# Attention values as traded 64-row halves of two heads, projections in bursts of four, query swap on VectorE

## The chip, the cores and the metric

The kernel runs on the eight cores of one Trainium2 chip. Each core works alone on two of the sixteen sequences. The time is the device time of the slowest core, in microseconds (us). Every core has five engines with a queue of its own: TensorE (PE in the profile, its weight loads PEld), VectorE (DVE), ScalarE (ACT), GpSimd (POOL) and SyncE (SP), which here only issues DMAs. An engine waits for another by a semaphore.

## The reference, cut to what matters

One layer of four residual stages: softmax attention with a rotary embedding, a feed-forward stage whose expert is picked by a router, causal linear attention, and the feed-forward stage again. The change is in the first:

```
q = rope(layernorm(x) @ Wq.T + bq); k = rope(layernorm(x) @ Wk.T + bk)   # 16 heads of 64
v = layernorm(x) @ Wv.T + bv
rope: out[2i] = x[2i]*cos - x[2i+1]*sin;  out[2i+1] = x[2i]*sin + x[2i+1]*cos
x = x + (softmax(q k.T / 32) @ v) @ Wo.T        # over 2048 keys, no mask
```

## The kernel before

**Layout.** One sequence has 2048 tokens and 1024 features. Keys and queries lie feature by token in bfloat16: one 128-row chunk holds two heads of 64 rows each, so eight chunks (head pairs). Values lie token by feature, with a column block of ones beside each head, so that the value product yields the sums of the softmax too.

**The attention loop** (`pe_attn_a`) runs for each sequence over 4 query groups of 512 tokens (`qg`), 8 head pairs (`hp`, also `r`), and 16 key tiles of 128 tokens (`kc`): 512 steps. A head pair with its 16 steps is called a *pass* here; there are 32 passes in a sequence and 64 in all. In step i TensorE waits until ScalarE has finished the exponentials of step i (semaphore `ex`), and then does:

1. `scores(i + 2)`, line 936: two matmuls with 64 rows of contraction, one for each head. One takes rows 0 to 63 of the array and the other rows 64 to 127, each into its own half of the score buffer `wide[i % 2]`. There are only two such buffers, so step i + 2 overwrites what ScalarE has just read.
2. `between(i)`: one matmul, with all 128 rows, of a threaded projection. In key tiles 0 to 7 it belongs to the query projection of the next group (line 956, bank 6), if there is one; in key tiles 8 to 15 to the output projection of the group before (line 856, bank 7), if there is one. So group 0 has query matmuls only, groups 1 and 2 have both, group 3 has output matmuls only. In key tile 12 a further matmul with a permutation (line 962) makes the pairwise swap of the new query chunk that the rotary embedding needs. In group 3 `pe_early_flip` transposes a tile for the next stage, in key tile 4.
3. `values(i - 1)`, line 946: two matmuls with all 128 rows, one for each head, into banks 4 and 5, which gather over the 16 key tiles.

**ScalarE** (line 1599) takes one 128 by 1024 exponential for each step, from `wide` to one of four buffers of `e_sb`. It waits for the scores (`st`) and for the values of four steps ago (`pv`).

**VectorE** (`dve_attn_a`) copies banks 4 and 5 out at the end of a pass (`evict`, line 1327, semaphore `nev`), adds the output projection to the residual (line 1281), normalizes (lines 1332 to 1339), takes the query chunk out of bank 6 (line 1365), and multiplies the swapped chunk by the sine (line 1264) and adds the cosine product (line 1268) that GpSimd has made (line 462). TensorE's first value matmuls of a pass wait for `nev`; in this kernel they come in the step of key tile 2, behind that step's scores.

Each engine's order of work is written out by hand in its function. Nothing reorders it.

Of the kernel before, what the change touches and what calls it, by code (L numbers as in the profile page):

```python
# [18 lines left out]
NT = S // 128  # L19
# [86 lines left out]
class Table:  # L106
# [24 lines left out]
def emit(nc, T):  # L131
# [219 lines left out]
    def pool_init(g):  # L351
# [534 lines left out]
    def pe_attn_a(t, n, s):  # L886
# [53 lines left out]
        def values(i):  # L940

            qg, hp, kc = place_of(i)
            for hh in range(2):
                if kc == 0 and i > 0:
                    t.wait_ge(sm["nev"], V("nev", (s, i // 16 - 1, hh)))
                ins = t.matmul(half[4 + hh], v_sb[:, kc, hp, hh * 64:hh * 64 + 128], e_sb[:, i % 4, hh * 512:(hh + 1) * 512],  # L946
                               start=(kc == 0), stop=(kc == NT - 1))
            ins.then_inc(sm["pv"], N("pv", (s, i)))

        def between(i):  # L950

            qg, r, kc = place_of(i)
            if kc < 8 and qg + 1 < NG:
                if kc == 0 and not (qg == 0 and r == 0):
                    t.wait_ge(sm["rope"], V("rope", (before_chunk((s, "q", qg + 1, r), 1), "t2")))
                ins = t.matmul(half[6], w_q[:, kc, r * 128:(r + 1) * 128], slot_x(s, qg + 1)[:, kc, :],  # L956
                               start=(kc == 0), stop=(kc == NCH - 1))
                if kc == 7:
                    ins.then_inc(sm["qmm"], N("qmm", (s, "q", qg + 1, r)))
            if kc == 12 and qg + 1 < NG:  # L960
                t.wait_ge(sm["qev"], V("qev", (s, "q", qg + 1, r)))
                t.matmul(half[6], psw[:], raw[:, r % 2, :], start=True, stop=True
                         ).then_inc(sm["qpm"], N("qpm", (s, "q", qg + 1, r)))
            if kc == 4 and qg == NG - 1 and r > 0:
                if r > 1 and (s == 0 or r < 5):
                    t.wait_ge(sm["trd"], V("trd", (n, 1, r - 2) if s == 0 else (1, r - 2)))
                else:
                    t.wait_ge(sm["rope"], V("rope", ((s, "q", NG - 1, NCH - 1), "t2")))
                if s == 0 or r < 5:
                    pe_early_flip(t, (n, 1, r - 1) if s == 0 else (1, r - 1))  # L970
            if kc >= 8 and qg > 0:
                cc = kc - 8
                if r == 0:
                    t.wait_ge(sm["nrm"], V("nrm", (s, (qg - 1) * 8 + cc)))
                    if cc == 0:
                        for hf in range(2):
                            t.wait_ge(sm[f"wo{hf}"], V(f"wo{hf}", n))
                if cc == 0 and not (qg == 1 and r == 0):
                    u = (qg - 1) * 8 + r - 1
                    t.wait_ge(sm["res"], V("res", (n, s, u // 2, u % 2)))  # L980
                ins = pe_out_mm(t, s, qg - 1, r, cc, 7)
                if kc == 15:
                    ins.then_inc(sm["om"], N("om", (n, s, (qg - 1) * 4 + r // 2, r % 2)))
# [307 lines left out]
    def dve_attn_a(v, n, s):  # L1291
# [49 lines left out]

        for i in range(NG * NCH + 1):
            qg, r = i // 8, i % 8
            if i > 0:
# [13 lines left out]
            if qg + 1 < NG:  # L1358
                key = (s, "q", qg + 1, r)
                v.wait_ge(sm["qmm"], V("qmm", key))  # L1360
                if i == 0 and s == 0:
                    v.wait_ge(sm["bq"], V("bq", n))
                prev = before_chunk(key, 2)
                v.wait_ge(sm["pt1"], V("pt1", prev))
                v.tensor_scalar(raw[:, r % 2, :], half[6], bq_c[:, r:r + 1], None, ALU.add  # L1365
                                ).then_inc(sm["qev"], N("qev", key))
                dve_rotate(v, key, "qpm", 6, slot_q(s, qg + 1)[:, r, :])
# [447 lines left out]
```

## Time and profile before

| | us |
|---|---|
| median of 3 runs (lowest, highest) | 3295.37 (3292.43, 3330.89) |
| the profiled execution | 3300.17 |
| its span on the slowest core, core 7 | 3298.6 |
| spans of the eight cores | 3250.9 to 3298.6 |
| TensorE busy | 3110.6 (94%) |
| ScalarE busy | 1750.7 (53%) |
| VectorE busy | 1456.2 (44%) |
| GpSimd busy | 725.7 (22%) |
| exponentials of the attention, 1024 on ScalarE | 1020.4 |

The busy shares are of the whole span. The two attention loops take about a third of it, from 207.7 to about 765 us and from about 957 to 1523 us, and in them ScalarE is busy nearly all the time, as TensorE is. Matmuls overlap with the next one, so that a row's duration is longer than the time that it adds; the distance between starts tells that.

### The profile page before, as it was taken

How to read it: one execution, taken by the hardware profiler on the slowest of the kernel's cores; microseconds unless marked ns; L12 is line 12 of the kernel's file. 1: busy time of each engine (PE TensorE's matmuls, PEld its weight loads, DVE VectorE, ACT ScalarE, POOL GpSimd, SP SyncE). 2: the span in 40 equal slices, each digit the busy share in tenths (PEclk: the TensorE clock that was granted, in tenths of full speed). 3: DMA queues.
4: the chain of work that ended last, by engine and by line, in shares of the span. 5: the costliest groups of instructions: out<-in, count | busy, mean ns of one | idle time of the engine just before them, and what ended most of it. 6: DMA issues, size and time to landing. Idle time of an engine off the chain costs nothing.

```text
span 3298.6 us, 48272 instructions; the slowest of 8 cores (3250.9 to 3298.6 us)
## 1 busy us (share of the span) xinstructions
PE 3110.6 (94%) x16066; PEld 1281.5 (39%) x16066; DVE 1456.2 (44%) x2180; ACT 1750.7 (53%) x2001; POOL 725.7 (22%) x838
## 2 busy tenths in 40 slices
PE   4899999997899999989999999999999989999999
PEld 2332222223432222223444444445544544444444
DVE  4735554565735545553322223156666543222222
ACT  4349999993439999985323222245545442232321
POOL 5500000001500000011322311133232432224111
PEclk9999999998999999999999999999999999999999
DMA  9200010124010001144443622511221545424111
GB/s 192 48 1 1 14 39 26 39 71 131 27 26 1 14 26 39 46 84 122 116 103 77 124 62 75 117 52 62 80 71 52 114 73 147 84 75 99 52 52 52
DMA packets 78990, 221.33 MB, mean 67 GB/s; under 512 B 13152, under 2 KB 17312, under 8 KB 78368
## 3 DMA queue, kind: packets, MB, share of 16 engines
q1 hardware_dynamic: 53824, 163.13, 15.0%
q0 software_dynamic: 24928, 55.11, 11.1%
q8 instruction: 139, 2.28, 0.3%
q14 instruction: 99, 0.81, 0.1%
HBM read 204.06 MB, written 69.21 MB: 83 GB/s over the span
## 4 chain that ended last, share of the span: by engine, by line
PE 75%; DVE 7%; ACT 7%; issue 5%; another core or an unknown queue 2%; DMA 2%; POOL 1%; DVEq 0%; ACTq 0%; SPq 0%; POOLq 0%
PE wide L1021 13%; PE wide L1042 13%; PE bank L946 11%; PE wide L936 7%; PE bank L1070 7%; PE wide L1091 6%; ACT e_sb L1599 5%; PE bank L1194 3%; PE bank L856 3%; PE bank L956 3%; PE bank L878 3%; PE bank L776 2%; DVE pv_x L1327 1%; PE bank L1091 1%
## 5 line engine op out<-in xcount | busy, mean ns | idle before, releaser
L1599 ACT ACTIVATE e_sb<-wide 128x1024 bf16<-128x1024 f32 x1024 | 1020.4, 1026 | 93.0 <-PE bank L946 36.6
L946 PE MATMUL bank<-e_sb,v_sb 128*128 128x512 bf16 x2048 | 619.9, 381 | 13.3 <-DVE pv_x L1327 9.9
L1021 PE MATMUL wide<-f_xnT,w1s 128*128 128x512 bf16 x2048 | 450.0, 381 | 9.7 <-ACT h_sb L1605 6.1
L1042 PE MATMUL wide<-h_sb,w2s 128*128 128x512 bf16 x2048 | 452.6, 379 | 0.0
L1605 ACT ACTIVATE h_sb<-wide,b1f 128x512 bf16<-128x512 f32 x256 | 175.5, 687 | 489.5 <-PE wide L1021 478.2
L936 PE MATMUL wide<-ring,k_sb 64*128 64x512 bf16 x2048 | 400.3, 387 | 23.5 <-ACT e_sb L1599 22.5
L462 POOL TENSOR_TENSOR rt<-raw,cos_t 128x512 bf16<-128x512 bf16 x128 | 146.7, 1151 | 863.2 <-DVE raw L1365 818.9
L1021 PEld LDWEIGHTS wide<-f_xnT,w1s 128*128 128x128 bf16 x2048 | 200.7, 98 | 253.7 <-issue 15.1
L1042 PEld LDWEIGHTS wide<-h_sb,w2s 128*128 128x128 bf16 x2048 | 198.7, 98 | 229.9
L936 PEld LDWEIGHTS wide<-ring,k_sb 64*128 64x128 bf16 x2048 | 102.1, 93 | 448.9 <-issue 448.9
L1632 ACT ACTIVATE rs_sb<-wide,b2f 128x512 bf16<-128x512 f32 x128 | 87.8, 687 | 334.9 <-PE wide L1042 305.1
L946 PEld LDWEIGHTS bank<-e_sb,v_sb 128*128 128x128 bf16 x2048 | 183.0, 98 | 190.6 <-issue 91.8
L1070 PE MATMUL bank<-wof,rs_sb 128*128 128x512 bf16 x1024 | 232.1, 387 | 17.5 <-DVE f_xt L1449 8.5
L399 POOL TENSOR_SCALAR rn<-mv 128x1 f32<-128x1 f32 x128 | 29.1, 227 | 879.8 <-DVE mv L1240 878.5
L1412 DVE COPY f_xnT<-bank 128x1024 bf16<-128x1024 bf16 x56 | 38.7, 692 | 414.5 <-PE bank L776 350.4
L1335 DVE RECIPROCAL pv_s<-pv_s 128x512 f32<-128x512 f32 x64 | 214.6, 3353 | 6.9 <-DVE pv_s L1333 0.5
L856 PE MATMUL bank<-a_wo,ring 128*128 128x512 bf16 x512 | 183.0, 397 | 10.6 <-DVE a_xt L1281 6.6
L1449 DVE SCALAR_TENSOR_TENSOR f_xt<-bank,f_xt 128x512 f32<-128x512 f32 x128 | 88.4, 692 | 216.4 <-PE bank L1070 203.8
L1327 DVE COPY pv_x<-bank 128x512 f32<-128x512 f32 x128 | 82.5, 687 | 218.5 <-PE bank L946 218.5
L529 POOL TENSOR_TENSOR f_xt<-f_xt,bo_bc 128x1024 f32<-128x1024 f32 x64 | 148.2, 2343 | 47.3 <-DVE r L1431 46.6
L1070 PEld LDWEIGHTS bank<-wof,rs_sb 128*128 128x128 bf16 x1024 | 101.0, 99 | 141.8 <-issue 30.1
L1684 ACT CAST af<-bank 128x512 bf16<-128x512 f32 x62 | 36.6, 590 | 213.8 <-PE bank L1110 213.8
(249 smaller groups left out, 3615.0 us busy)
## 6 DMA issues: line engine op xcount, KB each, us to landing
f_xt<-xs SPq DMA_DIRECT2D x64, 512.0 KB, 4.2
a_xt<-xin SPq DMA_DIRECT2D x48, 512.0 KB, 4.9
xs<-f_xt SPq DMA_DIRECT2D x32, 512.0 KB
b_xt<-xs SPq DMA_DIRECT2D x32, 512.0 KB, 3.6
xs<-b_xt SPq DMA_DIRECT2D x32, 512.0 KB
yout<-f_xt SPq DMA_DIRECT2D x32, 512.0 KB
xs<-a_xt SPq DMA_DIRECT2D x28, 512.0 KB
a_xe<-xin SPq DMA_DIRECT2D x16, 512.0 KB, 9.3
```

The source lines that it names most:

```text
L462: g.tensor_tensor(rt1[:, c % 2, :], raw[:, c % 2, :], cos_t[:, g_ * 512:(g_ + 1) * 512], ALU.mult).then_inc(sm["pt1"], N("pt1", key))
L529: g.tensor_add(f.xt[:, k % 8, :], f.xt[:, k % 8, :], f.bo[:]).then_inc(sm["padd"], N("padd", (n, k)))
L856: return t.matmul(half[bk], slot_q(s, qg)[:, cc, tl * 128:(tl + 1) * 128], w_o[:, cc, hf * 512:(hf + 1) * 512], start=(cc == 0), stop=(cc ...
L936: ins = t.matmul(wide[i % 2][:, hh, :], k_sb[r, hp, kc * 128:(kc + 1) * 128], slot_q(s, qg)[r, hp, :], start=True, stop=True)
L946: ins = t.matmul(half[4 + hh], v_sb[:, kc, hp, hh * 64:hh * 64 + 128], e_sb[:, i % 4, hh * 512:(hh + 1) * 512], start=(kc == 0), stop=(kc ...
L1021: ins = t.matmul(half[fc % 2], f.w1[s][:, c, fc * 128:(fc + 1) * 128], f.xnT[G % 2][:, c, :], start=(c == 0), stop=(c == NCH - 1))
L1042: ins = t.matmul(half[2 + jc % 2], f.w2[s][fc // 8][:, fc % 8, jc * 128:(jc + 1) * 128], f.h[:, fc, :], start=(fc == 0), stop=(fc == NFC - 1))
L1070: ins = t.matmul(half[4 + hf], f.rs[:, jc, tl * 128:(tl + 1) * 128], f.wo[:, jc, hf * 512:(hf + 1) * 512], start=(jc == 0), stop=(jc == NC ...
L1091: ins = t.matmul(half[b0 + hf], b_xnT[:, j % 2, cc, :], w[:, cc, hf * 512:(hf + 1) * 512], start=(cc == 0), stop=(cc == NCH - 1))
L1335: v.reciprocal(pv_s[:], pv_s[:]).then_inc(sm["nrm"], N("nrm"))
L1599: a.activation(e_sb[:, i % 4, :], wide[i % 2][:].rearrange("p a b -> p (a b)"), AF.Exp, scale=INV_SCALE_A).then_inc(sm["ex"], N("ex", (s, i)))
L1605: a.activation(F_[n].h[:, fc, :], half[fc % 2], AF.Gelu, bias=b1f[:, s, fc:fc + 1]).then_inc(sm["hev"], N("hev", (n, G, fc)))
```

## The change

TensorE: the value product of a step is cut into two halves of 64 key rows. `value_halves(i, rg)` issues one matmul with 64 rows for each of the two heads, on opposite halves of the array: the first head on rows `rows2[rg]`, the second on the other rows. The second call, with the other `rg`, trades the halves, so that after both each head has seen all 128 keys. Both halves of a head go into the same bank; the second call therefore waits for a new semaphore `pvh`, which the first call raises when it has finished. The first halves of step i - 1 are issued ahead of the wait for `ex` of step i, the second halves behind `scores(i + 2)` and `between(i)`. In key tile 15 both first halves (of steps 14 and 15) come behind the wait and ahead of the scores, and no value matmul is left for key tile 0. `turn` changes sides after each step.

`between` now issues the projections in bursts of four matmuls: the query projection in key tiles 2 and 6, the output projection in key tiles 9 and 12. The number of projection matmuls is the same.

The permutation matmul for groups 1 to 3 is gone. VectorE makes the swap with a `stream_shuffle` within 32 rows, and its sign now sits in the sine table; so the selection matrix that spreads the table has a second version, and `psw` (still used for keys and the first query group) has lost its minus sign. VectorE's order is new: query chunk out of the bank, residual, eviction, rotation, and then normalization.

```diff
         for b in range(NG):
-            s4 = sels[:, b, :].rearrange("p (h i two) -> p h i two", h=2, two=2)
-            g.affine_select(out=s4, in_=s4, compare_op=ALU.not_equal, fill=1.0, base=-32 * b,
-                            pattern=[[0, 2], [-1, 32], [0, 2]], channel_multiplier=1)
+            for k in range(2):
+                for two in range(2):
+                    s4 = sels[:, k, b, :].rearrange("p (h i two) -> p h i two", h=2, two=2)[:, :, :, two]
+                    g.affine_select(out=s4, in_=s4, compare_op=ALU.not_equal,
+                                    fill=-1.0 if (k, two) == (1, 0) else 1.0, base=-32 * b,
+                                    pattern=[[0, 2], [-1, 32]], channel_multiplier=1)
...
+        def value_halves(i, rg):
+
+            hp, kc = i // 16 % 8, i % 16
+            if rg != turn[0]:
+                t.wait_ge(sm["pvh"], last("pvh"))
             for hh in range(2):
-                if kc == 0 and i > 0:
+                if kc == 0 and i > 0 and rg == turn[0]:
                     t.wait_ge(sm["nev"], V("nev", (s, i // 16 - 1, hh)))
-                ins = t.matmul(half[4 + hh], v_sb[:, kc, hp, hh * 64:hh * 64 + 128], e_sb[:, i % 4, hh * 512:(hh + 1) * 512],
-                               start=(kc == 0), stop=(kc == NT - 1))
+                r = rows2[hh ^ rg]
+                ins = t.matmul(half[4 + hh], v_sb[r, kc, hp, hh * 64:hh * 64 + 128],
+                               e_sb[r, i % 4, hh * 512:(hh + 1) * 512],
+                               start=(kc == 0 and rg == turn[0]), stop=(kc == NT - 1 and rg != turn[0]))
+            if rg != turn[0]:
+                ins.then_inc(sm["pv"], N("pv", (s, i)))
+            else:
+                ins.then_inc(sm["pvh"], N("pvh"))
...
+        def between(i):
+
+            qg, r, kc = place_of(i)
+            if kc == 4 and qg == NG - 1 and r > 0 and (s == 0 or r < 5):
+                early_flip(qg, r)
+            if kc in (2, 6) and qg + 1 < NG:
+                query_burst(qg, r, range(kc - 2, kc + 2))
+            if kc in (9, 12) and qg > 0:
+                out_burst(qg, r, range(0, 4) if kc == 9 else range(4, 8))
...
         for i in range(n_st):
+            kc = i % 16
+            done = ([] if kc == 0 else [i - 1]) + ([i] if kc == 15 else [])
+            if kc < 15:
+                for j in done if i + 2 < n_st else ():
+                    value_halves(j, turn[0])
             t.wait_ge(sm["ex"], V("ex", (s, i)))
+            if kc == 15:
+                for j in done if i + 2 < n_st else ():
+                    value_halves(j, turn[0])
             if i + 2 < n_st:
                 scores(i + 2)
-            if i % 16 == 2:
-                values(i - 2)
-            between(i)
-            if i > 0 and i % 16 != 1:
-                values(i - 1)
-        values(n_st - 1)
+                between(i)
+                for j in done:
+                    value_halves(j, 1 - turn[0])
+                if done:
+                    turn[0] = 1 - turn[0]
...
+        v.wait_ge(sm["qev"], V("qev", key))
+        v.stream_shuffle(rt2[:, c % 2, :], raw[:, c % 2, :], PAIRS).then_inc(sm["shf"], N("shf", key))
+        v.wait_ge(sm["shf"], last("shf"))
+        v.tensor_tensor(rt2[:, c % 2, :], rt2[:, c % 2, :], sin_t[:, g_ * 512:(g_ + 1) * 512], ALU.mult
+                        ).then_inc(sm["rope"], N("rope", (key, "t2")))
```

TensorE's queue in a pass of group 1, in the kernel before, over key tiles 12 to 14. `wide<-ring,k_sb` are the scores, `bank<-e_sb,v_sb` the values, `a_wo` the output projection, `psw` the query swap.

```order
L936 MATMUL wide<-ring_0_65,k_sb 128x512 x2
L856 MATMUL bank<-a_wo,ring_4_69 128x512
L946 MATMUL bank<-e_sb,v_sb 128x512 x2
L936 MATMUL wide<-ring_0_65,k_sb 128x512 x2
L962 MATMUL bank<-raw,psw 128x512
L856 MATMUL bank<-a_wo,ring_4_69 128x512
L946 MATMUL bank<-e_sb,v_sb 128x512 x2
L936 MATMUL wide<-ring_0_65,k_sb 128x512 x2
L856 MATMUL bank<-a_wo,ring_4_69 128x512
L946 MATMUL bank<-e_sb,v_sb 128x512 x2
```

The same queue in the changed kernel, over key tiles 6 to 9 of such a pass (`L955` are the value halves; x4 is the second halves of one step and the first halves of the next):

```order
L940 MATMUL wide<-ring_0_65,k_sb 128x512 x2
L982 MATMUL bank<-ring_2_67,a_wq 128x512 x4
L955 MATMUL bank<-e_sb,v_sb 128x512 x4
L940 MATMUL wide<-ring_0_65,k_sb 128x512 x2
L955 MATMUL bank<-e_sb,v_sb 128x512 x4
L940 MATMUL wide<-ring_0_65,k_sb 128x512 x2
L955 MATMUL bank<-e_sb,v_sb 128x512 x4
L940 MATMUL wide<-ring_0_65,k_sb 128x512 x2
L860 MATMUL bank<-a_wo,ring_4_69 128x512 x4
L955 MATMUL bank<-e_sb,v_sb 128x512 x4
```

Each step had one whole matmul between scores and values; now most steps have none, and a burst step has four between one step's scores and the next one's.

VectorE's queue of one pass of group 1, before:

```order
L1327 COPY pv_x<-bank 128x512 x2
L1281 TENSOR_TENSOR a_xt<-a_xt,bank 128x512
L1332 COPY pv_s<-pv_x 64x512
L1333 COPY pv_s<-pv_x 64x512
L1335 RECIPROCAL pv_s<-pv_s 128x512
L1339 TENSOR_TENSOR ring_0_65<-pv_x,pv_s 64x512 x2
L1365 TENSOR_SCALAR raw<-bank,bq_c 128x512
L1264 TENSOR_TENSOR rt_79<-bank,sin_t 128x512
L1268 TENSOR_TENSOR ring_1_66<-rt_78,rt_79 128x512
```

And in the changed kernel:

```order
L1403 TENSOR_SCALAR raw<-bank,bq_c 128x512
L1335 TENSOR_TENSOR a_xt<-a_xt,bank 128x512
L1381 COPY pv_x<-bank 128x512 x2
L1316 STREAM_SHUFFLE rt_79<-raw 128x512
L1318 TENSOR_TENSOR rt_79<-rt_79,sin_t 128x512
L1322 TENSOR_TENSOR ring_1_66<-rt_78,rt_79 128x512
L1386 COPY pv_s<-pv_x 64x512
L1387 COPY pv_s<-pv_x 64x512
L1389 RECIPROCAL pv_s<-pv_s 128x512
L1393 TENSOR_TENSOR ring_0_65<-pv_x,pv_s 64x512 x2
```

The query chunk and the residual moved ahead of the eviction `pv_x<-bank`, and the rotation stands between eviction and normalization.

## Rows read from the trace of the kernel before

**Rows 1.** Span and mean granted TensorE clock of two of the eight cores.

```profile
core 0: 3254.5 us, clock 0.993
...
core 7: 3298.6 us, clock 0.986
```

**Rows 2.** Timeline of VectorE: start, duration, what; evictions ending passes, both sequences.

```profile
229.16 1.29 DVE L1327 COPY pv_x<-bank 128x512 f32<-128x512 f32 x2 [2.85 <-PE bank L946]
...
343.78 1.29 DVE L1327 COPY pv_x<-bank 128x512 f32<-128x512 f32 x2 [2.92 <-PE bank L946]
...
630.60 1.29 DVE L1327 COPY pv_x<-bank 128x512 f32<-128x512 f32 x2 [3.52 <-PE bank L946]
...
747.88 1.29 DVE L1327 COPY pv_x<-bank 128x512 f32<-128x512 f32 x2 [2.28 <-PE bank L946]
...
1091.47 1.29 DVE L1327 COPY pv_x<-bank 128x512 f32<-128x512 f32 x2 [2.92 <-PE bank L946]
...
1377.92 1.29 DVE L1327 COPY pv_x<-bank 128x512 f32<-128x512 f32 x2 [3.51 <-PE bank L946]
```

**Rows 3.** Timeline of TensorE, steps of a pass with a projection matmul each.

```profile
399.93 0.39 PE L936 MATMUL wide<-ring,k_sb 64*128 64x512 bf16 x2
400.25 0.39 PE L956 MATMUL bank<-ring,a_wq 128*128 128x512 bf16 x1
400.48 0.59 PE L946 MATMUL bank<-e_sb,v_sb 128*128 128x512 bf16 x2
401.00 0.39 PE L936 MATMUL wide<-ring,k_sb 64*128 64x512 bf16 x2
```

**Rows 4.** The same of steps without one, and ScalarE's exponentials beside them.

```profile
652.09 3.77 ACT L1599 ACTIVATE e_sb<-wide 128x1024 bf16<-128x1024 f32 x4 [0.17 <-PE wide L936]
...
652.41 0.39 PE L936 MATMUL wide<-ring,k_sb 64*128 64x512 bf16 x2
652.73 0.60 PE L946 MATMUL bank<-e_sb,v_sb 128*128 128x512 bf16 x2
653.27 0.39 PE L936 MATMUL wide<-ring,k_sb 64*128 64x512 bf16 x2
```

**Rows 5.** Timeline at the loop's start: first scores, first exponentials, the answer.

```profile
207.73 0.60 PE L936 MATMUL wide<-ring,k_sb 64*128 64x512 bf16 x4
...
209.50 3.81 ACT L1599 ACTIVATE e_sb<-wide 128x1024 bf16<-128x1024 f32 x4
...
210.67 0.39 PE L936 MATMUL wide<-ring,k_sb 64*128 64x512 bf16 x2 [2.33 <-ACT e_sb L1599]
...
211.58 0.61 PE L936 MATMUL wide<-ring,k_sb 64*128 64x512 bf16 x2 [0.20 <-ACT e_sb L1599]
...
215.28 0.39 PE L936 MATMUL wide<-ring,k_sb 64*128 64x512 bf16 x2
...
215.82 1.02 ACT L1599 ACTIVATE e_sb<-wide 128x1024 bf16<-128x1024 f32 x1 [0.46 <-PE wide L936]
```

**Rows 6.** Timeline at a pass's end: last values, eviction, first values of the next.

```profile
310.31 0.59 PE L946 MATMUL bank<-e_sb,v_sb 128*128 128x512 bf16 x2
...
311.08 1.29 DVE L1327 COPY pv_x<-bank 128x512 f32<-128x512 f32 x2 [2.92 <-PE bank L946]
...
311.92 0.39 PE L946 MATMUL bank<-e_sb,v_sb 128*128 128x512 bf16 x1
312.52 0.38 PE L946 MATMUL bank<-e_sb,v_sb 128*128 128x512 bf16 x1 [0.21 <-DVE pv_x L1327]
...
312.99 1.02 ACT L1599 ACTIVATE e_sb<-wide 128x1024 bf16<-128x1024 f32 x1 [0.58 <-PE bank L946]
```

**Rows 7.** Timeline of TensorE at an early transpose in group 3.

```profile
650.24 0.39 PE L936 MATMUL wide<-ring,k_sb 64*128 64x512 bf16 x2
650.56 0.62 PE L776 MATMUL bank<-ident,a_xn 128*128 128x128 bf16 x8
651.02 0.59 PE L946 MATMUL bank<-e_sb,v_sb 128*128 128x512 bf16 x2
```

**Rows 8.** Timeline of GpSimd in the kernel's first microseconds.

```profile
1.37 0.52 POOL L355 MEMSET t_sels<- 128x512 bf16 x1
...
2.38 0.27 POOL L361 TENSOR_SCALAR_AFFINE_SELECT psw<-psw 128x64 bf16<-128x64 bf16 x1
...
2.89 2.73 POOL L370 TENSOR_SCALAR_AFFINE_SELECT t_sels<-t_sels 128x128 bf16<-128x128 bf16 x4
5.55 4.38 POOL L372 MEMSET v_sb<- 128x5120 bf16 x1
```

**Rows 9.** Stages: us, busy us of each engine (instructions), clock: groups 1 and 2.

```profile
345.00:632.00 287.00, 281.90 (x1295) 81.58 (x1294) 148.78 (x177) 261.22 (x257) 18.44 (x16) 1.00 0.08 26
```

**Rows 10.** Groups by line, us 207 to 768: shapes, count, busy us, mean ns.

```profile
L1268 DVE TENSOR_TENSOR ring<-rt,rt 128x512 bf16<-128x512 bf16 x24 | 10.2, 426 | 4.1 <-DVE rt L1264 4.1
```

**Rows 11.** Timeline of TensorE behind the last eviction of the first sequence.

```profile
764.25 2.96 PE L878 MATMUL bank<-a_wv,ring 128*128 128x512 bf16 x13 [1.01 <-DVE pv_x L1327]
```

More of the change, by code:

```diff
@@ L54 @@
     "pt1",
+    "shf",
     "rope",
@@ L850, in pe_tables @@
                 t.wait_ge(sm["sin"], V("sin", i - 2))
-            t.matmul(half[4 + i % 2], sels[:, i // 2, :], tcs[:, i % 2, :], start=True, stop=True
+            t.matmul(half[4 + i % 2], sels[:, i % 2, i // 2, :], tcs[:, i % 2, :], start=True, stop=True
                      ).then_inc(sm["frq"], N("frq", i))
@@ new lines, in values_whole, with early_flip @@
+        def values_whole(i):
+            hp, kc = i // 16 % 8, i % 16
+            for hh in range(2):
+                ins = t.matmul(half[4 + hh], v_sb[:, kc, hp, hh * 64:hh * 64 + 128],
+                               e_sb[:, i % 4, hh * 512:(hh + 1) * 512], start=False, stop=(kc == NT - 1))
+            ins.then_inc(sm["pv"], N("pv", (s, i)))
+        def early_flip(qg, r):
+            if r > 1:
+                t.wait_ge(sm["trd"], V("trd", (n, 1, r - 2) if s == 0 else (1, r - 2)))
+            else:
+                t.wait_ge(sm["qev"], V("qev", (s, "q", NG - 1, NCH - 1)))
+            pe_early_flip(t, (n, 1, r - 1) if s == 0 else (1, r - 1))
@@ new lines, in query_burst, with out_burst @@
+        def query_burst(qg, r, ccs):
+            if ccs[0] == 0 and not (qg == 0 and r == 0):
+                t.wait_ge(sm["qev"], V("qev", before_chunk((s, "q", qg + 1, r), 1)))
+            for cc in ccs:
+                ins = t.matmul(half[6], w_q[:, cc, r * 128:(r + 1) * 128], slot_x(s, qg + 1)[:, cc, :],
+                               start=(cc == 0), stop=(cc == NCH - 1))
+            if cc == NCH - 1:
+                ins.then_inc(sm["qmm"], N("qmm", (s, "q", qg + 1, r)))
+        def out_burst(qg, r, ccs):
+            if ccs[0] == 0:
+                if qg == 1 and r == 0:
+                    for hf in range(2):
+                        t.wait_ge(sm[f"wo{hf}"], V(f"wo{hf}", n))
+                else:
+                    u = (qg - 1) * 8 + r - 1
+                    t.wait_ge(sm["res"], V("res", (n, s, u // 2, u % 2)))
+            for cc in ccs:
+                if r == 0:
+                    t.wait_ge(sm["nrm"], V("nrm", (s, (qg - 1) * 8 + cc)))
+                ins = pe_out_mm(t, s, qg - 1, r, cc, 7)
+            if cc == NCH - 1:
+                ins.then_inc(sm["om"], N("om", (n, s, (qg - 1) * 4 + r // 2, r % 2)))
@@ L950, in between @@
         def between(i):
             qg, r, kc = place_of(i)
[L953 to L983, printed above, removed]
+            if kc == 4 and qg == NG - 1 and r > 0 and (s == 0 or r < 5):
+                early_flip(qg, r)
@@ L989, in pe_attn_a @@
         t.wait_ge(sm["ones"], V("ones", s))
+        turn = [0]
         for i in range(n_st):
+            kc = i % 16
[3 more added lines that the diff above has]
+                    value_halves(j, turn[0])
             t.wait_ge(sm["ex"], V("ex", (s, i)))
+            if kc == 15:
+                for j in done if i + 2 < n_st else ():
+                    value_halves(j, turn[0])
             if i + 2 < n_st:
                 scores(i + 2)
-            if i % 16 == 2:
-                values(i - 2)
-            between(i)
-            if i > 0 and i % 16 != 1:
-                values(i - 1)
-        values(n_st - 1)
+                between(i)
[3 more added lines that the diff above has]
+                    turn[0] = 1 - turn[0]
+            else:
+                between(i)
+                for j in done:
+                    values_whole(j)
     def f_flip(t, n, k):
@@ L1268, in dve_rotate, with dve_rotate_own @@
         v.tensor_tensor(dst, rt1[:, c % 2, :], rt2[:, c % 2, :], ALU.add).then_inc(sm["rope"], N("rope", key))
+    PAIRS = [i ^ 1 for i in range(32)]
+    def dve_rotate_own(v, key, dst):
+        s, kind, g_, c = key
+        v.wait_ge(sm["qev"], V("qev", key))
[3 more added lines that the diff above has]
+                        ).then_inc(sm["rope"], N("rope", (key, "t2")))
+        v.wait_ge(sm["rope"], last("rope"))
+        v.wait_ge(sm["pt1"], V("pt1", key))
+        v.tensor_tensor(dst, rt1[:, c % 2, :], rt2[:, c % 2, :], ALU.add).then_inc(sm["rope"], N("rope", key))
     def dve_last_out(v, s, u):
@@ L1340, in normalize, with query @@
             ins.then_inc(sm["nrm"], N("nrm", (s, i)))
+        def query(i):
+            key = (s, "q", i // 8 + 1, i % 8)
+            v.wait_ge(sm["qmm"], V("qmm", key))
+            if i == 0 and s == 0:
+                v.wait_ge(sm["bq"], V("bq", n))
+            prev = before_chunk(key, 2)
+            v.wait_ge(sm["pt1"], V("pt1", prev))
+            v.tensor_scalar(raw[:, i % 2, :], half[6], bq_c[:, i % 8:i % 8 + 1], None, ALU.add
+                            ).then_inc(sm["qev"], N("qev", key))
         for i in range(NG * NCH + 1):
@@ L1357, in dve_attn_a @@
                 dve_early(v, (1, r), (1, r - 1) if r > 0 else (n, 1, NT - 1), "ldp", (1, "pre", r))
[L1358 to L1367, printed above, removed]
     def dve_router(v, n, s, part, bk):
```

18 lines of the change are left out of this document (11 added, 7 removed).

## The prediction

> **What bounds the kernel now.** I first read the span of each core: core 7 is the slowest, core 0 is 44 us shorter [rows 1]. Everything below is on core 7, whose profiled execution took 3300.17 us, 4.8 above the median of 3295.37. The change touches the attention loops and the first microseconds only, so the timelines of these stretches come next.
>
> The evictions mark the ends of passes. Their distances are (343.78 - 229.16)/7 = 16.37 us in query group 0, (630.60 - 343.78)/16 = 17.93 in groups 1 and 2 (17.90 in the second sequence), and (747.88 - 630.60)/7 = 16.75 in group 3 [rows 2]. With two sequences that is 16, 32 and 16 passes.
>
> Within a pass of groups 1 and 2 TensorE sets the pace: scores, a projection matmul 0.32 later, values 0.23 later, and the next scores 0.52 later, 1.07 in all [rows 3]. A step without a projection takes 0.86 [rows 4]. What four units cost in a plain stream can be told from the first four score matmuls: two pairs in 0.60, of which the last lasts 0.38, so a pair of 64-row matmuls adds 0.22 [rows 5] (I use 0.225), as one whole matmul adds 0.22 [rows 3]. So going from the pair to a whole matmul costs 0.32 - 0.225 = 0.1 extra. Going back costs as much: of the 0.52 from the first value matmul to the next scores the first takes 0.21 (a pair of them 0.59, the last 0.38), which leaves 0.31 for the second. Two such turns a step are 0.2 us.
>
> ScalarE comes close behind. Four exponentials in a row took 3.77, the last about 1.02, so its pitch is (3.77 - 1.02)/3 = 0.91 when nothing holds it [rows 4]: 14.56 for a pass of 16. That is the floor of the loop.
>
> The third thing to see is a loop between the two. An exponential that starts at 209.50 lets the scores of the step after next start at 210.67: 1.17. From scores at 215.28 to their exponential at 215.82 is 0.54 [rows 5]. Together 1.71, against two pitches of ScalarE, 1.82. Scores may thus come only 0.11 us late before ScalarE stands still, since there are two score buffers.
>
> **The change, part by part.**
>
> *Ordinary steps.* One score pair and two value pairs, all of 64 rows: 3 x 0.225 = 0.675 and no turn. The second halves also wait for the first ones to end: 0.39 after their start [rows 3] and a release. That release isn't in the trace; between engines it is 0.15 (exponential ending at 210.52, scores at 210.67 [rows 5]), within one at least 0. I take 0.15, so 0.54 in all. Even then a step is below 0.91, and ScalarE paces it. TensorE idles there, which costs nothing. Twelve or more of a pass's 16 steps are such.
>
> *Burst steps.* The four matmuls stand between the scores of step i + 2 and those of step i + 3. Scores 0.32, three further matmuls 0.65, the turn back 0.31, two value pairs 0.45: 1.73 until the next scores. ScalarE wants them after 0.91, or 1.02 with the slack. So each burst stops it for 0.71 us. The next score buffer is free only by then, so nothing is made up later. In groups 1 and 2 there are four bursts in a pass, in groups 0 and 3 two; 192 in all.
>
> The Trainium skill, TensorEngine Tiling (Array Packing), Key Properties, says that a change of tiling mode drains TensorE. The 0.32 against 0.225 agrees. Counting drains alone, this edit would be a gain; that count is the first rival.
>
> *A pass's end.* Times from the start E of the exponential of key tile 15. The first halves of steps 14 and 15 start at 1.17 and 1.395, only then the scores, at 1.62; their exponential at 2.16 instead of 1.82: 0.34 lost. The second halves wait until 1.395 + 0.54 = 1.935; the last pair starts at 2.16 and ends at 2.55. VectorE starts 0.18 after values end (310.90 to 311.08) and copies for 1.29, and the matmul follows 0.15 later (312.37 to 312.52) [rows 6]: 2.73, 4.02, 4.17. This matmul is the first half of key tile 0, and it now stands *ahead* of the scores of step kc 1. In the kernel before, the scores were ahead of it. Scores at 4.39, exponential at 4.93 where 4 x 0.91 + 0.34 = 3.98 were due: 0.95 lost. The burst of key tile 2 then falls into a late stretch: second halves at 4.71, scores 5.16, the next ones 6.89, exponential 7.43 for 6.75: 0.68, not 0.71.
>
> *Early transposes* (group 3, key tile 4): 0.32 and 0.46 [rows 7], a turn of 0.1, two pairs 0.45: 1.33, so 0.31 lost.
>
> *The query swap.* A matmul of 0.22 goes in 48 passes. VectorE gets a shuffle of 128x512 bf16, not in the trace: nearest are the bf16 sum, 0.43 [rows 10], and twice the long 32-bit copy, 1.29 [rows 6]; I take 0.7. VectorE was busy 148.8 of 287 us [rows 9], so either is free, and its new order has the query chunk and the residual done before the eviction is due. If VectorE were late there, TensorE would stand with it; it has some 8 us to spare. GpSimd's cosine product keeps its place.
>
> *Start.* GpSimd spends 2.73 on four selections of the table and 0.27 on a small one [rows 8]. Now sixteen of 128x64: between 16 x 0.19 = 3.0 (the distance of the small ones) and 16 x 0.68 = 10.9. I take 0.27 each, as the row nearest in size: 4.3, and 0.5 for the larger memset. The work behind waits for it: +2 us, at worst +9.
>
> **The sum.** A pass of groups 1 and 2: 14.56 + 0.34 + 0.95 + 0.68 + 3 x 0.71 = 18.66. Group 0: 14.56 + 0.34 + 0.95 + 0.68 + 0.71 = 17.24. Group 3: 14.56 + 0.34 + 0.95 + 2 x 0.71 + 0.31 = 17.58. The same rules for the kernel before give 16 x 1.075 + 0.22 (swap) + 0.38 (values at 312.52, not 0.22 after 311.92) = 17.80 for 17.93 measured; short by 0.1, which I add: 18.76, 17.34, 17.68. Against rows 2: 32 x 0.84 = 27, 16 x 0.97 = 15.5, 16 x 0.93 = 15, together 57 us, and 2 at the start. 3300.2 + 59 = 3359 profiled, **3355** for the median: 1.8% slower.
>
> **The rivals.** A comparison of this kernel can tell about 2% (66 us) from no change.
>
> *Faster: bursts hide behind ScalarE.* TensorE's work in a pass of groups 1 and 2 is 16 x 0.675 + 4 x 1.055 = 15.0, below today's 17.9; in groups 0 and 3 ScalarE's 14.56 would bound. That is 29 + 93 + 35 = 157 us less. With the pass's end kept (1.29 x 64 = 83) it comes to +2 - 157 + 83 = -72, 3223. For it: three turns in four are gone, and TensorE was 94% busy. Against it: the slack of 0.11 [rows 5]. It decides at a distance between scores of 1.02 in a burst step. 0.12.
>
> *Half the burst loss.* The scores behind a burst come up to 0.35 earlier than priced (turns that overlap the 64-row pairs, a shorter release): 192 x 0.35 = 67 less, 3288. The prices are all from rows, but none shows a burst. 0.15.
>
> *Halves that don't run side by side.* The scores' pairs do (two starts in one row, 0.39 [rows 3]), but no row shows it for accumulating matmuls that trade banks. Serial, a step takes 0.225 + 0.86 = 1.09, a pass 20 to 22.5: about +280 us, 3575. The same matmul count in rows then costs double, and the change would not do what it says. 0.05.
>
> The Trainium skill, TensorE: Matmul & The Clock Gate, Why this matters for your kernels, says that a matmul with few rows takes as long as a whole one and that the gain lies in tiles that run at once. By that rule the halves save no TensorE time even side by side.
>
> *The clock falls at passes' ends.* After 2.33 us of standing still, matmuls went to 0.61 for some 3.7 us [rows 5], the 1.2 GHz level. After 1.01 us they didn't [rows 11]. At the new pass's end TensorE stands 0.8 and 0.2 us (2.76 to 3.6, 3.95 to 4.17 above). If the clock fell each time, 3.7 us at half speed would cost some 1.2 a pass, 77 us: 3432. 0.06.
>
> The Trainium skill's page TensorE: Matmul & The Clock Gate, Part 1, has an idle TensorE fall back to half its clock; the 0.61 agrees.
>
> **How the numbers follow.** My forecast gets the remaining 0.62; its own range is 3325 to 3385, by the release (64 x 0.15 = 10 down), the start (7 up) and 0.3 a pass (19) either way. About a third of it lies above 3361. Faster by over 2%: 0.12 and 0.01 of luck, 0.13. Within 2%: 0.41 + 0.14 = 0.55. Slower: 0.21 + 0.05 + 0.06 = 0.32. The range takes in the half loss and some of the clock case and leaves the others out: 3280 to 3405.
>
> **What would show it.** Right: exponentials at 0.91 in ordinary steps; scores 1.7 apart across a burst, with ScalarE idle 0.7 behind each; scores of key tile 1 held by the eviction; evictions 18.8, 17.3 and 17.7 apart; halves starting in pairs. Wrong: ScalarE idle less than 0.4 behind a burst, evictions under 17 us apart, matmuls of 0.6, or VectorE late at an eviction.

## The result and the profile after

The changed kernel took 3359.98 us in the median of ten runs, the kernel before 3305.12 in ten. In some executions the cores of one die run at a lower granted clock and take some per cent longer; the medians hold them, the ratios here leave them out. The ratio is 1.0154 with a 95% interval of 1.0105 to 1.0204: slower by 1.5%, where 1.8% was forecast. The profiled execution took 3341.05 us.

The spans of the slowest core and of core 0, to be read against [rows 1]:

```profile
core 0: 3293.7 us, clock 0.995
...
core 5: 3339.5 us, clock 0.988
```

The page's groups of the attention loop (busy us, mean ns, then the idle time ahead of them and what ended it):

```profile
L1658 ACT ACTIVATE e_sb<-wide 128x1024 bf16<-128x1024 f32 x1024 | 974.9, 1029 | 188.0 <-PE wide L940 177.1
L955 PE MATMUL bank<-e_sb,v_sb 64*128 64x512 bf16 x4072 | 654.9, 379 | 86.6 <-DVE pv_x L1381 63.2
```

ScalarE stood idle for 188 us ahead of its exponentials, 177 of them for scores. In the kernel before it was 93. TensorE now waits 63 us for the evictions ahead of its value matmuls; before it was 10.

The evictions (VectorE's timeline, to be read against [rows 2]):

```profile
229.97 1.29 DVE L1381 COPY pv_x<-bank 128x512 f32<-128x512 f32 x2 [8.05 <-PE bank L955]
...
350.71 1.29 DVE L1381 COPY pv_x<-bank 128x512 f32<-128x512 f32 x2 [7.58 <-PE bank L955]
...
649.10 1.29 DVE L1381 COPY pv_x<-bank 128x512 f32<-128x512 f32 x2 [2.83 <-PE bank L955]
...
772.25 1.29 DVE L1381 COPY pv_x<-bank 128x512 f32<-128x512 f32 x2 [1.30 <-PE bank L955]
```

A pass is (350.71 - 229.97)/7 = 17.25 us in group 0, (649.10 - 350.71)/16 = 18.65 in groups 1 and 2, (772.25 - 649.10)/7 = 17.59 in group 3, against 16.37, 17.93 and 16.75. Each of these evictions waited for TensorE's values: VectorE was not late.

Around a burst (timelines of TensorE and ScalarE; the two rows of ScalarE are the stops at two bursts of one pass):

```profile
454.26 0.39 PE L940 MATMUL wide<-ring,k_sb 64*128 64x512 bf16 x2
454.58 1.04 PE L860 MATMUL bank<-a_wo,ring 128*128 128x512 bf16 x4
455.55 0.61 PE L955 MATMUL bank<-e_sb,v_sb 64*128 64x512 bf16 x4
455.99 0.38 PE L940 MATMUL wide<-ring,k_sb 64*128 64x512 bf16 x2
...
453.09 2.85 ACT L1658 ACTIVATE e_sb<-wide 128x1024 bf16<-128x1024 f32 x3 [0.59 <-PE wide L940]
456.53 2.85 ACT L1658 ACTIVATE e_sb<-wide 128x1024 bf16<-128x1024 f32 x3 [0.59 <-PE wide L940]
```

Scores at 454.26 and 455.99: 1.73 apart across the burst. The exponential that needs the later ones starts at 456.53. Three exponentials started at 453.09 and the next was due 3 x 0.91 later, at 455.82: 0.71 lost. (The row's 0.59 is less, since an exponential's end overlaps the next one's start.)

At a pass's end (VectorE's eviction, TensorE, ScalarE):

```profile
444.06 1.29 DVE L1381 COPY pv_x<-bank 128x512 f32<-128x512 f32 x2 [2.82 <-PE bank L955]
...
442.52 0.61 PE L955 MATMUL bank<-e_sb,v_sb 64*128 64x512 bf16 x4 [0.24 <-ACT e_sb L1658]
...
443.28 0.61 PE L955 MATMUL bank<-e_sb,v_sb 64*128 64x512 bf16 x4
...
444.90 0.37 PE L955 MATMUL bank<-e_sb,v_sb 64*128 64x512 bf16 x1 [0.80 <-DVE pv_x L1381]
445.50 0.37 PE L955 MATMUL bank<-e_sb,v_sb 64*128 64x512 bf16 x1 [0.22 <-DVE pv_x L1381]
445.63 0.46 PE L940 MATMUL wide<-ring,k_sb 64*128 64x512 bf16 x2
...
441.36 1.94 ACT L1658 ACTIVATE e_sb<-wide 128x1024 bf16<-128x1024 f32 x2 [0.58 <-PE wide L940]
443.50 1.94 ACT L1658 ACTIVATE e_sb<-wide 128x1024 bf16<-128x1024 f32 x2 [0.21 <-PE wide L940]
446.25 1.94 ACT L1658 ACTIVATE e_sb<-wide 128x1024 bf16<-128x1024 f32 x2 [0.81 <-PE wide L940]
448.73 3.77 ACT L1658 ACTIVATE e_sb<-wide 128x1024 bf16<-128x1024 f32 x4 [0.54 <-PE wide L940]
```

The first halves of key tile 0 wait for both copies, the scores stand behind them, and ScalarE stops for 446.25 - 443.50 - 2 x 0.91 = 0.93 us. Just before it lost 443.50 - 441.36 - 1.82 = 0.32, and behind it, at the burst of key tile 2, 448.73 - 446.25 - 1.82 = 0.66: three stops, 1.91 in all.

GpSimd at the start, to be read against [rows 8], and VectorE's new swap:

```profile
1.37 0.95 POOL L356 MEMSET t_sels<- 128x1024 bf16 x1
...
3.29 3.16 POOL L373 TENSOR_SCALAR_AFFINE_SELECT t_sels<-t_sels 128x64 bf16<-128x64 bf16 x16
6.36 4.38 POOL L376 MEMSET v_sb<- 128x5120 bf16 x1
...
445.28 0.68 DVE L1316 STREAM_SHUFFLE rt<-raw 128x512 bf16<-128x512 bf16 x1
```

### The profile page after: what moved, and what is told of

Read it like the earlier page. It is cut to its first block, busy times and chain, and to the rows that moved or that the text cites. A ratio compares the mean times of both kernels' runs of the same rounds, so it can differ in the third digit from the quotient of the medians.

```text
span 3339.5 us, 53375 instructions; the slowest of 8 cores (3293.7 to 3339.5 us)
## 1 busy us (share of the span) xinstructions
PE 3075.0 (92%) x18054; PEld 1326.6 (40%) x18054; DVE 1475.2 (44%) x2276; ACT 1705.9 (51%) x2001; POOL 727.4 (22%) x850
## 4 chain that ended last, share of the span: by engine, by line
PE 78%; DVE 7%; issue 6%; ACT 4%; DMA 2%; POOL 1%; another core or an unknown queue 1%; DVEq 0%; ACTq 0%; SPq 0%; POOLq 0%
PE bank L955 15%; PE wide L1061 13%; PE wide L1082 13%; PE wide L940 8%; PE bank L1110 7%; PE wide L1131 5%; PE bank L860 4%; PE bank L1234 3%; PE bank L882 3%; PE bank L982 3%; ACT e_sb L1658 3%; PE bank L780 2%; DVE pv_x L1381 2%; PE wide L834 1%
## 5 line engine op out<-in xcount | busy, mean ns | idle before, releaser
L1658 ACT ACTIVATE e_sb<-wide 128x1024 bf16<-128x1024 f32 x1024 | 974.9, 1029 | 188.0 <-PE wide L940 177.1
L955 PE MATMUL bank<-e_sb,v_sb 64*128 64x512 bf16 x4072 | 654.9, 379 | 86.6 <-DVE pv_x L1381 63.2
L955 PEld LDWEIGHTS bank<-e_sb,v_sb 64*128 64x128 bf16 x4072 | 173.2, 93 | 445.5 <-issue 443.0
L940 PEld LDWEIGHTS wide<-ring,k_sb 64*128 64x128 bf16 x2048 | 117.6, 93 | 262.1 <-issue 201.3
L860 PE MATMUL bank<-a_wo,ring 128*128 128x512 bf16 x512 | 132.8, 390 | 9.6 <-DVE a_xt L1335 6.3
```

The source lines that it names most:

```text
L860: return t.matmul(half[bk], slot_q(s, qg)[:, cc, tl * 128:(tl + 1) * 128], w_o[:, cc, hf * 512:(hf + 1) * 512], start=(cc == 0), stop=(cc ...
L940: ins = t.matmul(wide[i % 2][:, hh, :], k_sb[r, hp, kc * 128:(kc + 1) * 128], slot_q(s, qg)[r, hp, :], start=True, stop=True)
L955: ins = t.matmul(half[4 + hh], v_sb[r, kc, hp, hh * 64:hh * 64 + 128], e_sb[r, i % 4, hh * 512:(hh + 1) * 512], start=(kc == 0 and rg == t ...
L1658: a.activation(e_sb[:, i % 4, :], wide[i % 2][:].rearrange("p a b -> p (a b)"), AF.Exp, scale=INV_SCALE_A).then_inc(sm["ex"], N("ex", (s, i)))
```

## The experiments

**Theory A**, the prediction's sum carried on: ScalarE's floor is 14.56 us a pass, and what comes on top is how late scores are behind each long step and at the pass's end. An ordinary step with whole values (0.86 us) is already under ScalarE's pitch, so halves save nothing that counts there. **Theory B**, the main rival: bursts of four carry the whole loss, and halves do save TensorE's time. All pass lengths below come from evictions 1, 8, 24 and 31 of the first sequence in each run. The experiments start from the changed kernel, so all have the shuffle and VectorE's new order.

**1. Whole values, bursts of four.**

```diff
-                    value_halves(j, turn[0])
...
-                    value_halves(j, 1 - turn[0])
+            elif i > 0 and kc != 1:
+                values_whole(i - 1)      # and values_whole(i - 2) behind between(i) at kc == 2
```

> The changed kernel with its value products whole again, in the places that they had before (key tile 15's in the next pass's first step, key tile 0's in the step of key tile 2), and with the bursts of four and the shuffle kept. Theory A (the halves cost and bring nothing here: an ordinary step with whole values takes 0.86 us, already under ScalarE's 0.91, and the halves' pass end holds the scores): passes of about 16.5, 17.9 and 16.9 us in groups 0, 1 and 2, and 3, so about 45 us below the changed kernel and within 10 us of the kernel before. Theory B (the bursts carry the whole loss, the halves save TensorE's time): as slow as the changed kernel or slower, passes of 18.6 us and more in groups 1 and 2.

Ratio to the kernel before 1.0003 (0.9942 to 1.0064). Evictions and one pass end:

```profile
348.13 1.29 DVE L1384 COPY pv_x<-bank 128x512 f32<-128x512 f32 x2 [6.93 <-PE bank L968]
...
636.11 1.29 DVE L1384 COPY pv_x<-bank 128x512 f32<-128x512 f32 x2 [3.31 <-PE bank L968]
...
435.97 3.77 ACT L1661 ACTIVATE e_sb<-wide 128x1024 bf16<-128x1024 f32 x4
440.86 2.85 ACT L1661 ACTIVATE e_sb<-wide 128x1024 bf16<-128x1024 f32 x3 [1.12 <-PE bank L968]
...
438.97 0.39 PE L940 MATMUL wide<-ring,k_sb 64*128 64x512 bf16 x2 [0.52 <-ACT e_sb L1661]
439.29 1.04 PE L984 MATMUL bank<-ring,a_wq 128*128 128x512 bf16 x4
440.17 1.03 PE L968 MATMUL bank<-e_sb,v_sb 128*128 128x512 bf16 x4
```

Passes of 16.61, 18.00 and 16.87 us. The bursts are all there, and without the halves the larger part of the loss is gone, as theory A has it and theory B doesn't. At the pass's end ScalarE stops once, for 440.86 - 435.97 - 4 x 0.91 = 1.25, and not for scores: those it is to read were written from 438.97 on. Its row names the values (line 968). It has four `e_sb` buffers, and the next is free only when key tile 0's values have read it. The eviction lasted from 438.24 to 439.53; the burst of key tile 2 started at 439.29, so it runs in part while the eviction is awaited and outlasts it, and the values follow at 440.17. With halves the same place has the three stops of 1.91 us. That is 0.66 more, and the pass is 0.65 longer: what the halves cost, they cost at the pass's end.

**2. Halves, one projection matmul in each key tile.**

```diff
-            if kc in (2, 6) and qg + 1 < NG:
-                query_burst(qg, r, range(kc - 2, kc + 2))
-            if kc in (9, 12) and qg > 0:
-                out_burst(qg, r, range(0, 4) if kc == 9 else range(4, 8))
+            if kc < 8 and qg + 1 < NG:
+                query_burst(qg, r, [kc])
+            if kc >= 8 and qg > 0:
+                out_burst(qg, r, [kc - 8])
```

> The changed kernel with one projection matmul in each key tile (query in 0 to 7, output in 8 to 15) instead of bursts of four; traded halves and shuffle kept. Theory A: a step with a projection is 0.32 + 0.31 + 0.45 = 1.08 us, as long as before, so the halves save nothing there either; passes of 17.1, 18.5 and 17.5 us, about 40 us above the kernel before, nearly as slow as the changed kernel. Theory B: without bursts the loss is gone; passes of 17.9 us or less in groups 1 and 2, at or below the kernel before.

```profile
349.55 1.29 DVE L1384 COPY pv_x<-bank 128x512 f32<-128x512 f32 x2 [7.27 <-PE bank L955]
...
643.15 1.29 DVE L1384 COPY pv_x<-bank 128x512 f32<-128x512 f32 x2
...
445.09 0.38 PE L940 MATMUL wide<-ring,k_sb 64*128 64x512 bf16 x2
445.40 0.39 PE L982 MATMUL bank<-ring,a_wq 128*128 128x512 bf16 x1
445.73 0.61 PE L955 MATMUL bank<-e_sb,v_sb 64*128 64x512 bf16 x4
446.17 0.38 PE L940 MATMUL wide<-ring,k_sb 64*128 64x512 bf16 x2
```

Passes of 17.03, 18.35 and 17.39. A step takes 446.17 - 445.09 = 1.08, where whole values take 1.07 [rows 3]. Without any burst the passes add up to 16 x 0.66 + 32 x 0.42 + 16 x 0.64 = 34 us more than in the kernel before, and the median span of cores 0 to 3 is 3281.2 against 3254.6 us. Theory B had this version at or below the kernel before, and falls.

**3. Bursts of one** (three of each four matmuls left out).

```diff
-            for cc in ccs:
+            for cc in ccs[-1:]:
```

> The changed kernel with three of the four matmuls of each burst left out (the projections' sums are incomplete), everything else kept. It prices a burst: a step with a single one takes 1.08 us, 0.06 over what ScalarE allows, instead of 1.73, 0.71 over. Theory A: passes of 16.0, 16.1 and 16.3 us, about 120 us below the changed kernel, and exponentials 1.62 us apart behind a burst fall to about 1.0. If what stops ScalarE there were the turns of the array or the waits around a burst and not its length: 1.3 us and more remain.

Ratio 0.978 (0.964 to 0.992); passes of 15.97, 16.08 and 16.40. In groups 1 and 2 that is 18.65 - 16.08 = 2.57 less, for 0.65 x 4 = 2.6 of matmuls that stood ahead of the scores: the price of a burst is its length. Behind two of the shortened bursts ScalarE runs on (its timeline):

```profile
425.03 7.52 ACT L1662 ACTIVATE e_sb<-wide 128x1024 bf16<-128x1024 f32 x8
```

Eight in (7.52 - 1.02)/7 = 0.93 each.

**4. The first halves of key tile 0 behind the scores.**

```diff
-            if kc < 15:
+            if 1 < kc < 15:
...
                 between(i)
+                if kc == 1:
+                    value_halves(i - 1, turn[0])
```

> The changed kernel with the first halves of key tile 0 moved from ahead of the scores of key tile 1's step to behind them, so that these scores no longer wait for the eviction. If the prediction's 0.95 us at this place were the scores' own wait, a pass would be 0.9 shorter: 16.3, 17.7 and 16.6 us. Theory A, walked through with the next step: the first halves still wait for the eviction (4.17 us after the exponential of key tile 15), the second ones 0.54 more, and the scores of key tile 2 stand behind both, so the stop only moves one step on: passes within 0.1 us of 17.2, 18.6 and 17.5.

```profile
444.00 2.86 ACT L1663 ACTIVATE e_sb<-wide 128x1024 bf16<-128x1024 f32 x3 [0.21 <-PE wide L940]
447.49 1.02 ACT L1663 ACTIVATE e_sb<-wide 128x1024 bf16<-128x1024 f32 x1 [0.64 <-PE wide L940]
449.23 1.02 ACT L1663 ACTIVATE e_sb<-wide 128x1024 bf16<-128x1024 f32 x1 [0.71 <-PE wide L940]
```

Passes of 17.25, 18.65 and 17.43. The stop moved one exponential on (447.49 and 449.23: 0.76 and 0.83 lost, 1.59 together, as 0.93 and 0.66 before) and didn't shrink; only in group 3, which has no burst in key tile 2, is a pass 0.16 shorter. The first halves still waited for the eviction (the later one until 446.00), the second ones for them (446.52), and now the next step's scores stood behind both (446.95). What holds the scores is this whole stretch up to the burst of key tile 2, not the place of one matmul.

**5. Both halves on one side, no wait between them** (each head's first or last 64 keys of a tile are taken twice, the others left out).

```diff
-            if rg != turn[0]:
-                t.wait_ge(sm["pvh"], last("pvh"))
...
-                r = rows2[hh ^ rg]
+                r = rows2[hh]
```

> The changed kernel with both calls on the same side for a head, so that each head sees its own 64 rows twice (wrong keys), and without the wait between the two halves that only the trade needs. It prices the wait. The prediction's 0.54 (end of the first halves and a release) makes it 0.16 us a pass, at the pass's end alone: 17.1, 18.5 and 17.5 us, 10 us in all. If the wait stopped TensorE in every step: 16 x 0.1 or more, 1.6 us a pass.

```profile
349.43 1.29 DVE L1382 COPY pv_x<-bank 128x512 f32<-128x512 f32 x2 [7.36 <-PE bank L953]
...
644.23 1.29 DVE L1382 COPY pv_x<-bank 128x512 f32<-128x512 f32 x2 [2.71 <-PE bank L953]
```

Passes of 17.02, 18.43 and 17.47: the trade with its wait costs 0.22 us in groups 0, 1 and 2 and 0.12 in group 3. It is not paid in every step. 0.16 was forecast.

**6. The swap alone** (whole values, one projection matmul in each key tile, as before).

```diff
+            if kc == 2:
+                values_whole(i - 2)
+            if kc < 8 and qg + 1 < NG:
+                query_burst(qg, r, [kc])
+            if kc >= 8 and qg > 0:
+                out_burst(qg, r, [kc - 8])
+            if i > 0 and kc != 1:
+                values_whole(i - 1)
```

> The kernel before with only the query swap changed: by the shuffle on VectorE, with VectorE's new order. One matmul of 0.22 less in 48 passes: passes of 16.3, 17.7 and 16.7 us, about 8 to 10 us below the kernel before, which this comparison can hardly tell. If VectorE's new order made evictions late: passes longer by what they are late.

Ratio 0.9958 (0.9912 to 1.0004); passes of 16.33, 17.69 and 16.73. The new order of VectorE makes no pass longer, and the swap brings its 0.2 us where TensorE is full, in groups 1 and 2.

**7. Whole values, projections spread.**

```diff
+            qs, os_ = PLACE[(qg + 1 < NG, qg > 0)]   # groups 1, 2: two of the query in key tiles 1, 3, 5, 7,
+            if kc in qs and qg + 1 < NG:              # two of the output in 9, 11, 13, 15;
+                query_burst(qg, r, qs[kc])            # groups 0, 3: one in each odd key tile
+            if kc in os_ and qg > 0:
+                out_burst(qg, r, os_[kc])
```

> Whole value products as in the kernel before, with the shuffle, and the projection matmuls spread so that a step that is longer than ScalarE's pitch is followed by one that is shorter: two in every odd key tile in groups 1 and 2, one in every odd key tile in groups 0 and 3. No matmul is added or left out but for the swap. Theory A: a step of two is 0.32 + 0.43 + 0.43 + 0.10 = 1.29 us, followed by 0.86; passes of 16.0, 17.5 and 16.4 us, about 25 us below the kernel before (0.8%). Theory B (only the number of turns and matmuls counts): 48 swaps of 0.22 us saved, about 10 us below.

```profile
342.00 1.29 DVE L1384 COPY pv_x<-bank 128x512 f32<-128x512 f32 x2 [0.54 <-PE bank L968]
...
621.73 1.29 DVE L1384 COPY pv_x<-bank 128x512 f32<-128x512 f32 x2 [0.67 <-PE bank L968]
...
435.57 1.94 ACT L1661 ACTIVATE e_sb<-wide 128x1024 bf16<-128x1024 f32 x2 [0.21 <-PE wide L940]
437.72 1.94 ACT L1661 ACTIVATE e_sb<-wide 128x1024 bf16<-128x1024 f32 x2 [0.21 <-PE wide L940]
```

Passes of 16.00, 17.48 and 16.38. A pair of steps takes 437.72 - 435.57 = 2.15 = 1.29 + 0.86: TensorE sets the pace again. The same kernel once more:

> The spread with whole products once more, on one chip with the mixed version, since its first comparison had too few undisturbed runs for a ratio. From its passes (16.0, 17.5 and 16.3 us against 16.4, 17.9 and 16.7 of the kernel before): 16 x 0.37 + 32 x 0.44 + 16 x 0.35 = 26 us less, a ratio of 0.992. If the pass lengths didn't tell the program's time, the ratio would be 1.

This version rests on passes and spans. The median of cores 0 to 3 is 3224.3 and 3225.6 us in its two traces, against 3254.6 in the kernel before: 0.991.

**8. Halves where they pay, whole values at the pass's end, projections spread.**

```diff
+            halved = HALVED and 3 <= kc and i + 2 < n_st
+            if halved:
+                value_halves(i - 1, turn[0])
             t.wait_ge(sm["ex"], V("ex", (s, i)))
...
+            if kc == 2:
+                values_whole(i - 2)
+            if halved:
+                value_halves(i - 1, 1 - turn[0])
+                turn[0] = 1 - turn[0]
+            elif i > 0 and kc != 1:
+                values_whole(i - 1)
```

> Traded halves for key tiles 2 to 14, whole value products for key tiles 0, 1 and 15 in the kernel before's places, projections spread over the odd key tiles (two in groups 1 and 2, one in groups 0 and 3), shuffle. Theory A: in groups 1 and 2 ScalarE's 14.6 us and eight steps that are 0.28 late, and the pass's end, 17.0; groups 0 and 3, where TensorE has the slack, 15.6 and 16.2; together some 48 us below the kernel before (1.5%) and below the spread with whole products. If halves are worth nothing anywhere, it equals that spread: 16.0, 17.5 and 16.4, 25 to 30 us below.

```profile
339.69 1.29 DVE L1384 COPY pv_x<-bank 128x512 f32<-128x512 f32 x2 [0.39 <-PE bank L968]
...
610.14 1.29 DVE L1384 COPY pv_x<-bank 128x512 f32<-128x512 f32 x2 [0.45 <-PE bank L968]
```

```profile
427.94 0.38 PE L940 MATMUL wide<-ring,k_sb 64*128 64x512 bf16 x2
...
430.00 0.38 PE L940 MATMUL wide<-ring,k_sb 64*128 64x512 bf16 x2
```

Ratio 0.9827 (0.9746 to 0.9907); passes of 15.60, 16.90 and 16.07. It leaves nothing out and is faster than both kernels. Here the halves are worth 0.58 us a pass in groups 1 and 2 against experiment 7: a pair of steps takes 430.00 - 427.94 = 2.06 instead of 2.15. So theory A's "save nothing" holds for the changed kernel's placement and not for this one, where a step with projections is longer than ScalarE's pitch and the next one shorter. Once more:

> The mixed version once more beside it. From its passes (15.6, 16.9 and 16.1 us): 16 x 0.77 + 32 x 1.02 + 16 x 0.6 = 55 us less than the kernel before, a ratio of 0.983, and 0.991 against the spread with whole products: there the halves are worth 29 us.

Cores 0 to 3 had spans of 3188.7 to 3197.9 us, against 3250.9 at the least in the kernel before. Their median, 3196.5, is 0.991 of the 3225.6 in experiment 7's second trace, taken on the same chip: 29 us for the halves, as expected. This rests on cores 0 to 3 alone.

The passes of groups 0, 1 and 2, and 3 in one table:

| values | projections | group 0 | groups 1, 2 | group 3 |
|---|---|---|---|---|
| whole (before, with the swap matmul) | one a tile | 16.37 | 17.93 | 16.75 |
| whole | one a tile | 16.33 | 17.69 | 16.73 |
| whole | fours | 16.61 | 18.00 | 16.87 |
| halves | one a tile | 17.03 | 18.35 | 17.39 |
| halves (the change) | fours | 17.25 | 18.65 | 17.59 |
| whole | spread | 16.00 | 17.48 | 16.38 |
| halves but for the pass's end | spread | 15.60 | 16.90 | 16.07 |

The change of 0.72 us in groups 1 and 2 is thus -0.24 for the swap, +0.31 for the fours, +0.65 for the halves. (In the fours' row key tile 0's values also moved from ahead of `between` to behind it.)

## Why the prediction was right, and where it was not

- *Ordinary steps and halves in pairs:* as forecast. Four halves take 0.61, as two pairs of scores do (0.60 [rows 5]), and ScalarE runs at 0.91 between stops. The rival of halves one behind the other is out.
- *Burst steps:* 1.73 between scores and 0.71 lost, both as forecast. Experiment 3 shows that it is the length. The rivals that hid the bursts, wholly or by half, are out.
- *The pass's end:* stops of 0.32, 0.93 and 0.66 for the forecast 0.34, 0.95 and 0.68, and the scores held where it said. But it read as if moving that matmul mattered, and experiment 4 shows that it doesn't.
- *The weight of the parts:* the sum was told as bursts and pass's end. It left unsaid that bursts of four with whole values cost only 0.31 a pass over single ones, since ordinary steps then get shorter. The halves' share is twice that.
- *The 0.1 added to each pass* was the term that missed: the plain sums were 17.24, 18.66 and 17.58, and 17.25, 18.65 and 17.59 were measured. The rules' shortfall on the kernel before did not carry over; that is 64 x 0.1 = 6 us too much. What it consists of there stays open.
- *The second sequence:* group 3 was read in the first only. In the second one of its passes took 28.09 us on the slowest core before and 27.94 after, so the difference stayed; a mean for group 3 from there would have misled.
- *The swap:* the shuffle took 0.68 for the forecast 0.7.
- *Start:* sixteen selections took 3.16 us, not 4.3. With the memset (0.95 for 0.52) GpSimd's next piece starts 0.81 later, for the 2 forecast.
- *The clock:* it stayed at its upper level at the ends of passes, where TensorE stood 0.80 and 0.22 us: the matmuls there take 0.37 to 0.39, and not the 0.61 of [rows 5], and the granted clock from 443 to 447 us is 1.00.
- *The total:* 1.5% of the kernel before is 51 us, with 35 to 67 inside the interval. The measured passes add up to 16 x 0.88 + 32 x 0.72 + 16 x 0.84 = 51. The forecast's 59 was 6 too high for the 0.1 and about 1 for the start. That the rest agrees is partly luck: on cores 0 to 3, which scatter least, the median span grew by 39 us (3254.6 to 3293.9), since time was gained outside the loops.
- *Outside the loops* nothing but the start was forecast. Core 0's span grew by 39.2 us only. From first to last eviction its two loops took 534.5 and 532.7 us before, 559.5 and 560.4 after: 52.6 more, of which some 2 us are two passes of group 3 in the second sequence that were long on this core alone (18.38 and 18.70). Between the loops it was 5.6 less. That stretch isn't steady: the same kernel's two traces in experiment 7 differ there by 3.1. Behind the loops it was 7.5 less, and 3.9 of them have a cause that the traces show. From the last eviction to the first matmul with `w2s` core 0 took 45.65 us before and 41.74 after. First the kernel before (DMA queue, VectorE, TensorE), then the DMA queue of the changed one:

```profile
1522.53 1.04 SPq L599 DMA_DIRECT2D a_xt<-xin  x2
...
1532.16 1.29 DVE L1281 TENSOR_TENSOR a_xt<-a_xt,bank 128x512 f32<-128x512 f32 x2 [9.99 <-DMA a_xt<-xin]
...
1532.99 1.89 PE L856 MATMUL bank<-a_wo,ring 128*128 128x512 bf16 x8 [2.84 <-DVE a_xt L1281]
```

```profile
1561.21 0.81 SPq L603 DMA_DIRECT2D a_xt<-xin  x2
```

In the old order VectorE's last residual sum stood behind the last eviction (1514.14), so `a_xt` was written out and reloaded late: the reload was issued 8.4 us behind the eviction. VectorE waited 9.99 us for it, and TensorE 2.84 and later 0.74 for VectorE's sums. In the new order the sum is ahead of the eviction (1560.89), the reload is issued 0.3 behind it, and TensorE waits for none of these sums. Experiment 6, which has VectorE's new order but neither halves nor bursts, took 41.75 on core 0. On cores 0 to 3 this stretch took 44.6 to 46.2 us before, 41.74 after, and 41.75 to 43.44 in experiment 6. So this gain comes from VectorE's new order, whose effect the forecast looked for inside the loops only. The other 3.6, nearly all in the causal linear attention (592.7 us before, 589.2 after), stay open.

## What to carry to other kernels

Where two engines hand a double buffer to and fro, add up the loop (here 1.71 us for two steps) and compare it with twice the slower engine's pitch (1.82). The difference is all that a step may be late, so work threaded into the loop goes in pieces spread so that each long step is followed by a short one, and not into bursts that save turns. A wait on an eviction belongs behind the work that feeds the other engine; work that does not depend on the eviction can fill that gap, as far as it fits. In experiment 1 the burst outlasted the eviction, and the values that ScalarE's next buffer needed stood behind it.

## What the runs showed of the hardware

A turn between 64-row pairs and whole matmuls costs 0.1 us each way: 454.58 - 454.26 = 0.32 where a pair adds 0.22, and 0.31 beyond three whole matmuls of 0.22 in 455.55 - 454.58 = 0.97. With one whole matmul instead of four the way back takes 445.73 - 445.40 = 0.33. Halves that trade sides into one bank follow 0.54 us after each other's start (443.28 against 442.52 + 0.22), by a wait within TensorE. When the two heads' halves start apart (444.90 and 445.50 above), scores follow 0.13 us behind the later one. That fits two sides of the array that run on their own, the first being free already; no run tests it. A shuffle of 128x512 in bf16 took 0.68 us on VectorE, more than the bf16 sum's 0.43 [rows 10].
